# A recommendation tower on one core: one tile transposed earlier, GpSimd's gathers dealt out in other portions

**Profile.** One profiled execution on the slowest core, in us unless ns is written; L12 is line 12 of the kernel. 1 busy time (PEld: TensorE's weight loads), 2 busy tenths in 40 slices (PEclk: granted clock), 3 DMA queues, 4 the chain that ended last, 5 costly groups with the idle time before them and its releaser, 6 DMA issues.

```text
span 384.8 us, 4528 instructions
## 1 busy us (share of the span) xinstructions
PE 340.3 (88%) x1774; PEld 142.9 (37%) x1774; DVE 299.2 (78%) x160; ACT 106.7 (28%) x207; POOL 290.3 (75%) x159
## 2 busy tenths in 40 slices
PE   5757868989996499999997799979998999998997
PEld 5747523323331123533342234423342335332445
DVE  6951249889977978879959999798479998995810
ACT  0002232265007200461038002631074006505102
POOL 6777887219988898889887998799437974499840
PEclk9996999999999989999999999989999999999999
DMA  6795999999599999994899999983999999900000
GB/s 151 196 265 143 245 253 259 260 237 260 166 254 250 245 253 255 247 239 130 204 244 246 245 247 247 246 205 95 260 258 256 260 260 258 254 13 3 0 2 0
DMA packets 42009, 78.03 MB, mean 203 GB/s; under 512 B 16227, under 2 KB 24688, under 8 KB 41922
## 3 DMA queue, kind: packets, MB, share of 16 engines
q1 hardware_dynamic: 23962, 71.44, 75.1%
q10 hardware_dynamic: 14346, 5.36, 5.4%
q0 software_dynamic: 3680, 0.95, 2.2%
HBM read 75.56 MB, written 5.35 MB: 210 GB/s over the span
## 4 chain that ended last, share of the span: by engine, by line
PE 41%; POOL 25%; issue 11%; DMA 7%; DVE 6%; SPq 4%; ACTq 3%; ACT 2%; POOLq 0%; DVEq 0%
PE y_ps L639 34%; POOL emb L374 14%; POOL pz L397 11%; DMA ring<-x_dram 5%; DVE z L442 5%; ACTq L568 2%; PE m_ps L726 2%; DMA w_b<-in_L_rec_W 2%; DVE z L424 1%; ACT x_ps L511 1%; SPq L303 1%; PE m_ps L717 1%; PE x_ps L659 1%; SPq L314 1%; PE m_ps L701 1%
## 5 line engine op out<-in xcount | busy, mean ns | idle before, releaser
L442 DVE TENSOR_TENSOR z<-x_ps,ring 128x2048 f32<-128x2048 f32 x92 | 204.7, 2282 | 23.7 <-PE y_ps L639 12.1
L397 POOL TENSOR_TENSOR pz<-xdup,ring 128x2048 f32<-128x2048 f32 x36 | 163.0, 4557 | 44.5 <-ACT xdup L511 35.8
L639 PE MATMUL y_ps<-z,wl 128*64 128x512 f32 x736 | 169.4, 597 | 11.9 <-DVE z L442 10.6
L374 POOL DMA_INDIRECT emb<-in_tbl,idx x115 | 126.5, 1100 | 35.6 <-issue 32.8
L639 PEld LDWEIGHTS y_ps<-z,wl 128*64 128x64 f32 x736 | 51.4, 138 | 117.2 <-issue 102.8
L639 PE MATMUL y_ps<-pz,wl 128*64 128x512 f32 x288 | 71.1, 616 | 10.3 <-POOL pz L397 10.3
L424 DVE TENSOR_TENSOR z<-left,ring 128x2048 f32<-128x2048 f32 (+1 forms) x24 | 50.3, 2123 | 28.7 <-DMA ring<-x_dram 12.3
L511 ACT ACTIVATE x_ps<-y_ps 64x512 f32<-64x512 f32 x64 | 36.5, 570 | 93.9 <-PE y_ps L639 93.3
L639 PE MATMUL y_ps<-z,w0s 128*64 128x512 f32 x160 | 36.7, 598 | 5.6 <-DVE z L424 5.6
L639 PEld LDWEIGHTS y_ps<-pz,wl 128*64 128x64 f32 x288 | 20.5, 140 | 54.3 <-issue 35.2
L522 ACT ACTIVATE xs<-y_ps 128x512 f32<-128x512 f32 x24 | 14.3, 598 | 77.5 <-PE y_ps L639 77.1
(11 more groups left out here) (58 smaller groups left out, 121.6 us busy)
## 6 DMA issues: line engine op xcount, KB each, us to landing
ring<-x_dram SPq DMA_DIRECT2D x122, 512.0 KB, 16.1
left<-x_dram SPq DMA_DIRECT2D x7, 512.0 KB, 12.4
x_dram<-x0t ACTq DMA_DIRECT2D x8, 256.0 KB
emb<-in_tbl,idx POOLq DMA_INDIRECT x115
w_h<-in_L_rec_W ACTq DMA_DIRECT2D x2, 512.0 KB, 12.4
wl<-w_h SPq DMA_DIRECT2D x4, 256.0 KB
wt<-in_W_top SPq DMA_DIRECT2D x2, 384.0 KB
w_h<-in_L_rec_W ACTq DMA_DIRECT2D x2, 336.0 KB, 15.1
```

The lines of the kernel that those rows point to most:

```text
L374: pool.indirect_dma_start(out=emb[:, tile % 2, DIM * t:DIM * (t + 1)], out_offset=None, in_=tables[t], in_offset=bass.IndirectOffsetOnAxis ...
L397: pool.tensor_tensor(out=pz[:, unit.index % PZR, :, :], in0=xdup[:, source.spread, None, :].broadcast_to([P, UNIT, PC]), in1=ring[:, slot, ...
L442: dve.tensor_tensor(out=z[:, unit.index % ZR, :, :], in0=x_ps[:, source.spread, None, :].broadcast_to([P, UNIT, PC]), in1=ring[:, slot, :, ...
L639: op = pe.matmul(y_ps[HID * c:HID * (c + 1), bank, :], weights, products[:, CH * c:CH * (c + 1)], start=start, stop=stop)
```

**Old kernel.**

| | before |
|---|---|
| time, median of three | 386.98 us |
| the profiled execution, its time and its span | 386.63 us, 384.8 us |
| TensorE (PE) busy, share of the span | 340.3 us, 88% |
| VectorE (DVE) busy | 299.2 us, 78% |
| GpSimd (POOL) busy | 290.3 us, 75% |
| ScalarE (ACT) busy | 106.7 us, 28% |
| mean granted TensorE clock (of full speed) | 0.982 |
| loads of the ring, hardware queue 1: bytes, share of 16 engines | 71.44 MB, 75.1% |
| PE idle for products of VectorE (layers 1, 2), of GpSimd, of VectorE (layer 0) | 10.6, 10.3, 5.6 us |
| the loading queue's wait for the stores of tiles 1, 2, 3 | 43.5 us, 3 times |
| GpSimd's wait for layer inputs (four times) | 35.8 us, longest 14.5 |

**Reference program.**

```python
# 512 samples, 32 fields, 16 numbers per embedding, three layers of 64 maps
e = jnp.stack([tbl_f[ids[:, f]] for f in range(32)], axis=1)       # (512, 32, 16)
x0 = xk = e
for W in (W0, W1, W2):                                             # (32, 32 or 64, 64)
    xk = relu(einsum('bmd,bhd,mhk->bkd', x0, xk, W))
    outs.append(sum(xk, axis=2))
h = concatenate(outs + [dense_ctx], axis=1)                        # (512, 208)
y = relu(relu(h @ W_top1 + b_top1) @ W_top2 + b_top2) @ W_top3     # (512, 1)
```

**Change tried.** The transposes of tile 1 stand ahead of unit 6 of layer 1 of pair 0 instead of ahead of unit 2 of its layer 2, and ScalarE copies and stores the transposed tile ahead of that layer's evacuation instead of behind that of the next layer 0. The 64 gathers of tiles 2 and 3 are dealt out anew: behind the products of layers 1 and 2 of pairs 0 to 4 stood 0 and 4, 15 and 0, 15 and 0, 15 and 0, 15; now 11 and 3, 11 and 2, 11 and 3, 10 and 3, 10.

```diff
--- before.py
+++ after.py
@@ -64,7 +64,7 @@
 
 
 
-GATHERS = {(2, 0): 4, (1, 1): 15, (1, 2): 15, (1, 3): 15, (1, 4): 15}
+GATHERS = {(1, 0): 11, (2, 0): 3, (1, 1): 11, (2, 1): 2, (1, 2): 11, (2, 2): 3, (1, 3): 10, (2, 3): 3, (1, 4): 10}
 assert sum(GATHERS.values()) == 2 * FIELDS
 
 TRANSPOSE_AT, DENSE_AT, MLP3_AT = 5, 4, 1
@@ -604,6 +604,9 @@
                 copy_turned(n)
             for p in range(PAIRS - 2):
                 t = p // 2
+                if p == 0:
+                    copy_x0(1)
+                    store_x0(1)
                 evac(1, p)
                 if p % 2 == 0 and t > 0:
                     top1(t)
@@ -612,7 +615,7 @@
                 evac(0, p + 1)
                 if p % 2 == 1 and t > 0:
                     top3(t)
-                if p % 2 == 0:
+                if p % 2 == 0 and t > 0:
                     copy_x0(t + 1)
                     store_x0(t + 1)
                 evac(2, p)
@@ -777,9 +780,9 @@
                             if made // UNIT == u:
                                 turn(n)
 
-                    job(1, 0, middle={1: lambda: turn_by_unit(6), 3: lambda: turn_by_unit(7)})
+                    job(1, 0, middle={1: lambda: turn_by_unit(6), 3: lambda: turn_by_unit(7), 6: lambda: transposes(1)})
                     job(0, 1)
-                    job(2, 0, middle={2: lambda: transposes(1)})
+                    job(2, 0)
                 elif p % 2 == 0:
                     job(1, p)
                     mlp1(t)
```

**Outcome.** New time over old: 0.9716, so faster.

The changed kernel takes 377.32 us (median; 377.09 to 378.37, four runs); on the same chip the kernel before takes 388.0 us. The ratio is 0.9716, with a 95% interval of 0.9664 to 0.9767: faster by 2.8%, or about 11 us. The profiled span falls from 384.8 to 375.3 us.

The account below looks back on a forecast made before the run. GpSimd, almost without a gap from 85 to 262 us, was taken to hold up TensorE. Of TensorE's idle 8.5 + 4.6 + 2.3 = 15.4 us, two thirds, 10 us, would come back: 377 us, range 371 to 383.

Parts of the forecast that it names:

- Eleven gathers just fill the gap: GpSimd's 14.53 us idle until 85.30, layer 1 of pair 0: eleven gathers at 1.40 us, 15.4 us, just fill it.
- the forecast's way to a slower kernel: Gathers against loads take some 2.9 us each, GpSimd's first product about 20 us late; about 392 us; slower by over 1%: 0.06.
- The block ahead of a layer 2 product shrinks by more than TensorE waited there: Four or five fewer gathers ahead of GpSimd's layer 2 product: 5.6 to 7 us, more than TensorE's 3.72 us wait at 135.32.
- The store moves ahead, so the first load of pair 2 starts near 89 us: Transposes, at 89.47, and store move about 12 us ahead; pair 2's first load, at 101.82, can start near 89.
- Of 15.4 us of TensorE's idle time two thirds come back: TensorE's idle time in three stretches, 8.5, 4.6 and 2.3 us, together 15.4; two thirds, 10 us, won back.
- the next limit: In the first two stretches VectorE (busy 89% and 91%) and loads filling the DMA engines (1.05 and 1.04) take over as limits.
- The tail behind the last loads stays as it is: End of the kernel, behind the last loads: no change expected.

**Why the prediction was right, and which half of its reasoning was not.**

The main cause: before the change GpSimd, not TensorE, set the pace of pairs 1 to 4 (a pair is half a tile of 128 samples, a round of the main loop). It worked there without a gap, at 39.5 to 41.0 us from one layer 2 to the next (four products of 4.5 us and 15 gathers), and TensorE waited 10.3 us for its products. The change moves eleven gathers into 14.5 us in which GpSimd had nothing to do, and spreads that relief over the pairs that it limits. With five gathers fewer ahead of it, less the 1.7 us that the filled gap runs over, layer 2 of pair 1 starts 4.5 us earlier; with 13 gathers a round the pace is 38.3 us, and layer 2 of pair 4 starts 9.6 us earlier. Of TensorE's wait 1.2 us are left. The new portions of gathers alone brought the time to 0.972 of the time before, the whole change, run beside them, to 0.971.

- *Eleven gathers just fill the gap* held. The estimate was 15.4 us for eleven gathers; they took 16.4 (one of 2.91 and one of 1.91 us among them), and GpSimd's next product started at 86.97 us, 1.7 us later than before. TensorE did not wait for it. That each of the eleven takes 2.9 us, the forecast's way to a slower kernel, came true for one of them.
- *The block ahead of a layer 2 product shrinks by more than TensorE waited there* named the right wait but a mechanism that is too narrow. With 12 gathers ahead of the product and 3 behind it, still 15 a pair, the time was 0.992 of that before and the pace was unchanged: the sum of GpSimd's work in a pair counts, not its order. With the gap filled but 15 gathers kept in pairs 1 to 3 it was 0.991: both parts are needed, the gap to take the gathers and an even relief of the pairs.
- *The store moves ahead, so the first load of pair 2 starts near 89 us* is the step that failed. The transposes did run 12.4 us earlier (at 77.11 us), and the store of their tile was issued at 78.40; the load that waits for it came at 102.56 us, 0.7 us later than before. The store has some 1,100 packets of about half a kilobyte. Issued while the loads of pair 1 filled all engines, it moved none of them from 80 to 84 us, and most of them only after 89, when the last load of pair 1 had been issued. The view of the DMA queues of the changed kernel, from 80 to 84 us, where q10 has no row, then from 78 to 89 and from 89 to 103 us (queue: packets, MB, share of 16 engines; q1 are the loads, q10 is the store):

```profile
q1 hardware_dynamic: 200, 0.71, 99.5%
...
q1 hardware_dynamic: 578, 2.11, 95.1%
q10 hardware_dynamic: 227, 0.12, 4.9%
...
q1 hardware_dynamic: 835, 3.02, 75.9%
q10 hardware_dynamic: 877, 0.42, 14.6%
```

  Before, the same store was issued at 91.74 us, when the last loads were running out, and landed within 10 us: 1,104 of its packets moved from 91 to 102 us.

```profile
q1 hardware_dynamic: 485, 1.73, 56.9%
q10 hardware_dynamic: 1104, 0.54, 17.1%
```

  The Trainium skill, "DMA: Bandwidth & Descriptors", section "Queues, rings and completion order", says that each DMA engine goes round the queues that have work, one packet at a time. This trace agrees that the two queues share the engines (from 78 to 89 us 578 packets of loads and 227 of the store), but shows no turns at the start: for 4 us only the loads moved, 200 packets to none. Whether the store's packets stood in their queue by then, and why they began so late, is not shown. The early transposes alone gave 0.9955 of the time before (0.9922 to 0.9989) and the load at 102.09 us, so this half of the forecast mechanism is worth under 1% while GpSimd sets the pace, and beside the new portions of gathers no gain from it was seen (0.971 with it, 0.972 without, each to within 0.8%); where the remainder comes from is open.
- *Of 15.4 us of TensorE's idle time two thirds come back* gave 10 us, and 9.5 us of span were gained, but the sum was made otherwise. All of TensorE's idle time fell by 7.8 us, from 44.5 to 36.7: it waits 9.1 us less for GpSimd and 2.4 us more for VectorE, as the forecast said of the next limit, and 1.1 us less for the rest. The other 1.7 us are busy time, a term that the prediction did not have: the 288 matmuls on GpSimd's products take 3.0 us less, by the clock, and all others together 1.3 us more. After the waits of 3.72 and 2.27 us for GpSimd the granted clock fell, to 0.59 of full speed from 136 to 140 us and 0.66 from 256 to 260; the levels are 1.2 and 2.4 GHz, and eight matmuls took 3.21 and 3.56 us there instead of 1.94. In the changed kernel it is 1.00 in every stretch read from 92 to 330 us, but 0.87 in the first 40 us against 0.91 before. So the expected idle time came back only in part, and the clock made up for what the early store did not give: that the sum agrees to half a microsecond is in part luck. The clock's share differs from run to run, too: in a profile with the new portions of gathers alone (a span of 380.3 us) it fell to 0.72 from 204 to 210 us. The "TensorE: Matmul & The Clock Gate" page of the Trainium skill, section "Part 1: The HAM clock gate", describes two levels, the lower one for an idle engine; the trace agrees in that the fall follows waits, but not every one: behind a wait of 2.49 us, ahead of 215.90, the clock stayed at 1.00.
- *The tail behind the last loads stays as it is* held: from the end of the last load's issue (328.28 us before, 318.80 after) to the end of the span it is 56.5 us in both kernels.

The kernel before, by its timeline: the first matmuls on GpSimd's products in layer 2 of pairs 1, 3 and 4, with the wait ahead of them:

```profile
135.32 3.21 PE L639 MATMUL y_ps<-pz,wl 128*64 128x512 f32 x8 [3.72 <-POOL pz L397]
...
215.90 1.94 PE L639 MATMUL y_ps<-pz,wl 128*64 128x512 f32 x8 [2.49 <-POOL pz L397]
...
255.41 3.56 PE L639 MATMUL y_ps<-pz,wl 128*64 128x512 f32 x8 [2.27 <-POOL pz L397]
```

And by the view of stretches, where its clock fell (length; busy time of PE, PEld, DVE, ACT, POOL; granted clock; DMA share; GB/s), to be read at the granted clock, the third number from the end:

```profile
136.00:140.00 4.00, 4.00 (x12) 1.05 (x10) 2.41 (x2) 0.00 (x0) 4.00 (x2) 0.59 1.03 254
...
256.00:260.00 4.00, 4.00 (x14) 1.13 (x12) 4.00 (x3) 0.00 (x0) 4.00 (x2) 0.66 0.49 126
```

What TensorE waits for in the changed kernel between 92 and 262 us is VectorE alone: 7.0 us for products of layers 1 and 2 (5.7 before) and 2.1 us for those of layer 0 (2.6 before), while VectorE waits 9.8 us there for loads of the ring ahead of layer 0 (8.5 before). GpSimd still works there with a single wait of 1.4 us, so it stands close behind; what fewer gathers a pair would bring was not run.

**What to carry to other kernels.**

When an engine has no idle time over several rounds of a loop, count its work per round and move whole pieces of it to where it stands idle; shuffling them within the round left the pace here as it was (39.5 to 41.0 us a round in one block, 39.6 to 41.0 in two). Spread the relief over the rounds that the engine limits: the same eleven gathers taken out of the last round alone left it idle for 9 us. And do not take the issue of a store for its landing: behind a full queue of loads a small-packet store issued 13 us earlier landed no earlier (the load behind it started at 102.6 us against 101.8), so look at what is in flight first.

**What the runs showed of the hardware.**

- A store of half-kilobyte packets beside a queue full of loads with packets of 3.6 KB in the mean (0.71 MB / 200): issued at 78.40 us, none of it moved from 80 to 84 us, and the load that waits for it came 24 us after its issue, against 10 us where the loads were running out (101.82 - 91.74).
- A wait of 2.27 us was followed by a granted clock of 0.66 over 4 us, and the eight matmuls behind it took 1.6 us more (3.56 against 1.94); a wait of 2.49 us, ahead of 215.90, was not followed by a fall. With the new portions of gathers alone, three waits of 1.29, 1.38 and 1.21 us between 198 and 205 us were followed by one (0.72 from 204 to 210 us, eight matmuls in 3.54 us).
- Single gathers took up to 2.9 us before the change, and two took 5.0 us in the changed kernel (at 152.00 and 228.62), instead of 0.94, while the DMA engines were full (share 1.05 from 152 to 157 and from 228 to 234 us). What held them is not shown.
